# Weight parts moved from GpSimd to VectorE, and the expert loop reordered, in a Hyena + MoE layer

**Trace summary.** The page is one execution under the profiler, slowest core; times in us unless marked ns, Lnnn a source line. Parts: engine busy times, 40 slices in busy tenths (PEclk is TensorE's granted clock), DMA queues, the critical chain, the costliest instruction groups (busy, mean ns, idle before and its releaser), DMA issues. The chain is left out here.

```text
span 1127.7 us, 16367 instructions
## 1 busy us (share of the span) xinstructions
PE 933.6 (83%) x5597; PEld 477.4 (42%) x5597; DVE 904.5 (80%) x1274; ACT 741.0 (66%) x1372; POOL 264.7 (23%) x551
## 2 busy tenths in 40 slices
PE   4889997287899999999999999999999994237840
PEld 2689796142333333333333333333333332135630
DVE  5876676577799999999999999999999964754636
ACT  4742432456788888888888888888888883306741
POOL 1400000247352112122111111111111111517660
PEclk9989999589999999999999999999999997557985
DMA  6123030122112212212212212211211114202214
GB/s 156 52 64 116 1 78 1 52 113 90 33 32 42 47 33 52 55 34 51 55 35 50 54 35 51 54 36 40 46 35 30 18 18 99 80 9 52 46 43 113
DMA packets 74474, 59.16 MB, mean 52 GB/s; under 512 B 50127, under 2 KB 66679, under 8 KB 71799
## 3 DMA queue, kind: packets, MB, share of 16 engines
q1 hardware_dynamic: 69084, 52.74, 19.1%
q0 software_dynamic: 2080, 4.20, 1.6%
q10 hardware_dynamic: 3228, 1.18, 0.6%
HBM read 33.58 MB, written 10.49 MB: 39 GB/s over the span
## 5 line engine op out<-in xcount | busy, mean ns | idle before, releaser
L1374 DVE TENSOR_REDUCE at_maxes<-ps_m 128x1 f32<-128x1024 f32 x512 | 604.0, 1210 | 44.5 <-PE ps_m L1452 39.2
L1329 ACT ACTIVATE at_prob<-ps_s 128x512 f32<-128x512 f32 x1008 | 520.6, 605 | 110.9 <-PE ps_s L1437 110.8
L1452 PE MATMUL ps_m<-so_k,so_q 64*128 64x512 f32 x1024 | 408.2, 465 | 5.1 <-DVEq L1406 4.2
L1437 PE MATMUL ps_s<-so_q,so_k 64*128 64x512 f32 x1008 | 368.3, 444 | 26.3 <-ACT at_prob L1329 11.8
L1437 PEld LDWEIGHTS ps_s<-so_q,so_k 64*128 64x128 f32 x1008 | 167.1, 184 | 320.4 <-ACT at_prob L1329 296.9
L1468 PE MATMUL ps_o<-at_prob,so_v 128*32 128x512 f32 x2048 | 273.6, 606 | 0.0
L1452 PEld LDWEIGHTS ps_m<-so_k,so_q 64*128 64x128 f32 x1024 | 169.5, 185 | 49.3 <-DVE at_maxes L1374 29.4
L1251 POOL TENSOR_TENSOR so_neg_parts<-at_neg,at_zeros 128x4 fp32r<-128x4 f32 x64 | 12.9, 202 | 508.2 <-DVE at_neg L1380 508.2
L1468 PEld LDWEIGHTS ps_o<-at_prob,so_v 128*32 128x32 f32 x2048 | 40.3, 108 | 65.1 <-ACT at_prob L1329 44.9
L455 ACT ACTIVATE hy_buf_b<-hy_ps 128x512 f32<-128x512 f32 x24 | 18.1, 752 | 52.3 <-PE hy_ps L699 34.0
L1394 DVE RECIPROCAL at_den<-at_whole 64x64 f32<-64x64 f32 x64 | 35.1, 548 | 21.1 <-POOL at_whole L1260 19.3
(11 more groups left out here) (324 smaller groups left out, 1096.2 us busy)
## 6 DMA issues: line engine op xcount, KB each, us to landing
at_groups<-at_o_out SPq DMA_DIRECT2D x256, 32.0 KB, 2.1
so_k<-scr_k SPq DMA_DIRECT2D x30, 256.0 KB
so_q<-scr_q SPq DMA_DIRECT2D x60, 128.0 KB
so_q<-at_neg_T SPq DMA_DIRECT2D x256, 1.0 KB
hy_m_fwd<-in_c_fwd_dram SPq DMA_DIRECT2D x1, 2112.0 KB, 7.9
hy_m_inv_i<-in_c_inv_dram SPq DMA_DIRECT2D x1, 2112.0 KB, 8.2
hy_spec_re<-hy_spec_re SPq DMA_DIRECT2D x2, 1056.0 KB, 7.1
hy_spec_im<-hy_spec_im SPq DMA_DIRECT2D x2, 1056.0 KB, 11.8
```

The costliest lines, as they stand in the source:

```text
L1329: act.activation(prob[n % 3][:, BANK * j:BANK * (j + 1)], score_bank(n * CHUNK + j), ACT.Exp)\
L1374: dve.tensor_reduce(maxes[:, t % NT, half:half + 1], ps_m[:, half, :], AX.X, ALU.max).then_inc(max_done, 1)
L1437: pe.matmul(score_bank(at), k_op[b][0:TILE_ROWS, P * k:P * (k + 1)], q_op[b][0:TILE_ROWS, BANK * c:BANK * (c + 1)], start=True, stop=True)\
L1452: ins = pe.matmul(ps_m[:, c // 2, BANK * (c % 2):BANK * (c % 2 + 1)], q_op[h % G][rows, P * i:P * (i + 1)], k_op[h % G][rows, BANK * c:BAN ...
```

**Old kernel.**

| what | us |
|---|---|
| median of the runs | 1128.18 |
| the profiled execution's own time | 1129.53 |
| its span on the core | 1127.7 |
| VectorE's routing chain in the expert stage, first operation to ex_before_tile (L1923) | 967.92 to 986.54 |
| PE's list of rows (L2118), first to last start | 998.99 to 1005.92 |
| VectorE's last at_unit (L1956) starts; its next operation (L1961) starts | 1002.36; 1006.36 |
| first product of experts 0 to 3 on PE (L2055) starts | 1018.61, 1027.57, 1036.41, 1044.45 |
| the same of expert 4 | 1052.48 |
| one ex_hid_lo (L1996) on VectorE, mean | 0.701 |
| granted TensorE clock, 980 to 1000; 1020 to 1040; 1040 to 1060 | 0.50; 0.82; 1.00 |
| first read-back (L1796) issued; VectorE starts on the first quarter | 1100.25; 1103.84 |

**Computes.**

```python
probs = softmax(x @ wr)                       # x: 2048 x 128, wr: 128 x 8 experts
top1 = argmax(probs); top2 = argmax(logits without top1)
loc1 = cumsum(m1) - 1; loc2 = cumsum(m2) - 1 + m1.sum(0)   # place in the expert, 512 places each
buf[top1, s1] = x; buf[top2, s2] = x          # 8 experts x 512 rows x 128
h = relu(einsum('ecd,edf->ecf', buf, w1) + b1)             # 512 hidden values
y = (einsum('ecf,efd->ecd', h, w2) + b2) * 0.8
moe = g1 * y[top1, s1] + g2 * y[top2, s2]
out = x + layernorm(x' + moe)                 # x' is the residual of the block
```

**Modification.**

- The low parts of the weights of experts 2 to 7 are made by VectorE: two experts while PE makes the list of rows, two after the gates, two behind the first and second expert. GpSimd's fetches wait for the pair whose buffer they overwrite.
- ScalarE calls Exp once on a zero at the end of the stage before.
- The rows of expert e+1 are split ahead of the relu of expert e; PE turns the rows of e+2 ahead of the w1 product of e+1, and turns the results of e-1 ahead of the w2 product of e. ScalarE takes the result of e-1 in step e (before: e-2), VectorE copies the rows of e-2 at the end of step e (before: e-3, ahead of the differences).
- Of the four full relu values of an expert VectorE makes the last, ahead of its difference.
- Results are scattered to row 16 p + i of the scratch instead of 128 i + p, so that each partition reads back four neighbouring rows per quarter. The target list costs three more small operations, one of them ahead of the list of sources.

```diff
@@ attention_output, ScalarE
+            act.activation(ro.warm[:, 1:2], ro.warm[:, 0:1], ACT.Exp)
@@ experts, SyncE
-                    of = scr["back"][L * w:L * (w + 1), :].rearrange("(i p) d -> p i d", p=P)
+                    of = scr["back"][L * w:L * (w + 1), :].rearrange("(p i) d -> p i d", p=P)
@@ experts, GpSimd
-            for e in range(2, NE):
-                pool.wait_ge(w_hi_ready, e - 1)
-                ew.pool_lo(pool, e, ew.unsplit(e, er)).then_inc(w_lo_ready, 1)
             def fetch(e):
+                if e % 2 == 0:
+                    pool.wait_ge(w_lo_ready, e // 2 + 1)
...
-            pool.wait_ge(w_lo_ready, NE - 2)
@@ experts, ScalarE
-                    act.activation(hid[f], ps_h[:, f, :], ACT.Relu, bias=bias)
+                    if f < FT - 1:
+                        act.activation(hid[f], ps_h[:, f, :], ACT.Relu, bias=bias)
...
+            upper_rows(0)
             for e in range(NE):
-                upper_rows(e)
-                if e >= 2:
-                    take_y(e - 2)
+                if e + 1 < NE:
+                    upper_rows(e + 1)
                 hidden(e)
-            take_y(NE - 2)
+                if e:
+                    take_y(e - 1)
             take_y(NE - 1)
@@ experts, VectorE
+            def weights_lo(e):
+                dve.wait_ge(w_hi_ready, e - 1)
+                ew.lo_of(dve, e, ew.unsplit(e, er)).then_inc(w_lo_ready, 1)
+
+            weights_lo(2)
+            weights_lo(3)
             dve.wait_ge(list_mm, 1)
             link(dve.tensor_copy(found[:, :], ps_t[:, 0:n]))
+            link(dve.scalar_tensor_tensor(out=place_of[:, :], in0=found[:, :], scalar=float(NT), in1=ps_t[:, n:2 * n],
+                                          op0=ALU.mult, op1=ALU.add))
...
+                    if f == FT - 1:
+                        link(dve.tensor_scalar(hid[f], ps_h[:, f, :], ro.b1_T[:, e * FT + f:e * FT + f + 1], 0.0,
+                                               ALU.add, ALU.max))
                     dve.tensor_tensor(hid_lo[e % 2][f], hid[f], hid_hi[e % 2][f].bitcast(F32),
                                       ALU.subtract).then_inc(lo_ready, 1)
...
+            weights_lo(4)
+            weights_lo(5)
+            lower_rows(0)
             for e in range(NE):
-                lower_rows(e)
-                if e >= 3:
-                    take_rows(e - 3)
+                if e + 1 < NE:
+                    lower_rows(e + 1)
                 lows(e)
-            for e in range(NE - 3, NE):
+                if e < 2:
+                    weights_lo(6 + e)
+                else:
+                    take_rows(e - 2)
+            for e in range(NE - 2, NE):
                 take_rows(e)
@@ experts, PE
+                    if e and f == FT - 1:
+                        pe.wait_ge(lo_ready, e * FT)
...
             turn_rows(0)
+            turn_rows(1)
             hidden(0)
-            turn_rows(1)
             for e in range(NE):
+                if e + 2 < NE:
+                    turn_rows(e + 2)
                 if e + 1 < NE:
                     hidden(e + 1)
-                if e + 2 < NE:
-                    turn_rows(e + 2)
-                second(e)
                 if e:
                     turn_y(e - 1)
+                second(e)
             turn_y(NE - 1)
```

More of the change, by code:

```diff
@@ L1294, in beside @@
                 if u in (7, 8):
-                    ew.pool_lo(pool, u - 7, ew.raw[u - 7])
+                    ew.lo_of(pool, u - 7, ew.raw[u - 7])
                 if u == 9:
@@ L1521, in __init__ @@
         self.g2 = sb("g2", [P, 1])
+        self.warm = sb("warm", [P, 2])
         self.be2 = sb("be2", [P, 1])
@@ L1565, in attention_output @@
         wr_zeroed = sem("wr_zeroed")
+        warm_zeroed = sem("warm_zeroed")
         logits_T_ready = sem("logits_T_ready")
@@ L1588, in _ @@
         def _(pool):
+            pool.memset(ro.warm[:, 0:1], 0.0).then_inc(warm_zeroed, 1)
             pool.memset(wr[:, NE:32], 0.0).then_inc(wr_zeroed, 1)
@@ L1597, in _ @@
             act.activation(ro.b2_T[:, :], ps[:, 1, NE * FT:NE * FT + NE], ACT.Copy)
+            act.wait_ge(warm_zeroed, 1)
+            act.activation(ro.warm[:, 1:2], ro.warm[:, 0:1], ACT.Exp)
         @block.vector
@@ L1685, in scalar_hi, with lo_of @@
         return act.activation(w2[:, :, :], raw[1], ACT.Copy)
-    def pool_lo(self, pool, e, raw):
+    def lo_of(self, eng, e, raw):
         for k, all_of in ((0, (slice(None),) * 2), (1, (slice(None),) * 3)):
             hi, lo = self.part[e]["hi"][k][all_of], self.part[e]["lo"][k][all_of]
-            ins = pool.tensor_tensor(lo, raw[k], hi.bitcast(F32), ALU.subtract)
+            ins = eng.tensor_tensor(lo, raw[k], hi.bitcast(F32), ALU.subtract)
         return ins
@@ L1744, in experts @@
         found = sb("found", [P, N_SLOT_COL])
+        place_of = sb("place_of", [P, N_SLOT_COL])
+        spare = sb("spare", [P, N_SLOT_COL])
         second_of = sb("second_of", [P, N_SLOT_COL])
@@ L1924, in _ @@
                               ALU.subtract).then_inc(counts_ready, 1)
+            dve.tensor_scalar(spare[:, :], ro.spare, float(NT - 1), None, ALU.add)
             link(dve.tensor_scalar(tile_of[:, :], ro.row[:, :], ro.row[:, 0:1], 1.0 / P, ALU.subtract, ALU.mult))
@@ L1958, in _ @@
                                       of.to_broadcast([P, NT // 4, P]), ALU.is_equal).then_inc(unit_ready, 1)
+            def weights_lo(e):
[3 more added lines that the diff above has]
+            weights_lo(3)
             dve.wait_ge(list_mm, 1)
             link(dve.tensor_copy(found[:, :], ps_t[:, 0:n]))
+            link(dve.scalar_tensor_tensor(out=place_of[:, :], in0=found[:, :], scalar=float(NT), in1=ps_t[:, n:2 * n],
+                                          op0=ALU.mult, op1=ALU.add))
             link(dve.scalar_tensor_tensor(out=found[:, :], in0=ps_t[:, n:2 * n], scalar=float(P), in1=found[:, :],
                                           op0=ALU.mult, op1=ALU.add))
-            dve.scalar_tensor_tensor(out=empty[:, :], in0=found[:, :], scalar=0.5, in1=ro.spare, op0=ALU.is_lt, op1=ALU.mult)
+            dve.scalar_tensor_tensor(out=empty[:, :], in0=found[:, :], scalar=0.5, in1=spare[:, :], op0=ALU.is_lt, op1=ALU.mult)
             link(dve.tensor_scalar(second_of[:, :], found[:, :], L + 0.5, -float(L), ALU.is_ge, ALU.mult))
@@ L1967, in _ @@
             dve.tensor_scalar(source[:, :], second_of[:, :], 1.0, 0.0, ALU.subtract, ALU.max).then_inc(source_ready, 1)
-            dve.scalar_tensor_tensor(out=target[:, :], in0=empty[:, :], scalar=-1.0, in1=found[:, :],
+            link(dve.tensor_scalar(found[:, :], found[:, :], L + 0.5, float(L - NT), ALU.is_ge, ALU.mult))
+            link(dve.tensor_tensor(found[:, :], found[:, :], place_of[:, :], ALU.add))
+            dve.scalar_tensor_tensor(out=target[:, :], in0=empty[:, :], scalar=-float(NT), in1=found[:, :],
                                      op0=ALU.add, op1=ALU.add).then_inc(target_ready, 1)
@@ L1983, in lower_rows @@
             def lower_rows(e):
+                if e:
+                    dve.wait_ge(h_lo_ready, e)
                 dve.wait_ge(h_hi_ready, e + 1)
```

**Outcome.** The edit saved 1.4% of the run time.

| | before | after |
|---|---|---|
| median of four runs, us | 1128.32 (1127.71 to 1130.03) | 1112.26 (1110.75 to 1116.46) |
| ratio, with 95% interval | | 0.9861 (0.9832 to 0.9890) |
| the profiled execution's own time; its span | 1129.53; 1127.7 | 1112.72; 1110.6 |

What follows compares the result with a forecast made beforehand. VectorE's routing chain, then GpSimd's indirect DMAs, then the read-back were taken to bound the last 160 us. Savings of 10.8 + 8.5 + 1.5 = 20.8 us gave 1107.4 us; the forecast was 1107.2, between 1102.5 and 1112.5.

Steps and rivals of the forecast that it cites:

- The main cause: Routing chain on VectorE: without GpSimd's low weight parts its operations run faster, so the fetches start about 10.8 us sooner.
- the first four subtractions: VectorE's gap of 3.3 us behind at_unit: four low weight parts of about 0.65 us each fit in free.
- The second cause: Expert loop: with rows split a step ahead, GpSimd hardly waits for result rows, giving back about 8.5 of 9.4 us.
- The floor of 81.0 us: GpSimd's 32 fetches and 32 scatters: 63.1 us busy plus 17.9 issuing, which the loop cannot beat.
- The relu on VectorE: Expert loop: no saving of its own booked; eight relus of 0.81 us appear only in the case of a slower kernel.
- The read-back: Behind the last scatter: runs of 2 KB instead of 512 B save about 1.5 us, then VectorE bounds as before.
- The mild miss: Expert loop: a step of 7.2 us, GpSimd waits some 4 us again, kernel 1111 us; no separate chance given.
- the other end: GpSimd not to blame; twelve low parts and eight relus lengthen VectorE's path and each step: about 1141 us; chance of slower 0.03.

**Why the prediction was right in two causes, wrong in the third and too high in its sum.**

**The main cause: GpSimd's subtractions had slowed VectorE's routing chain. Right.** The prediction let the fetches start 10.8 us sooner. Of these 10.4 were to come from VectorE's operations, slow beside GpSimd's subtractions of weights (one of 128x128 took 1.25 us, alone 0.29), 0.6 from the Exp that ScalarE calls a stage ahead, less 0.2 for a longer list. Measured from the first routing operation to the first fetch: 40.50 us before, 29.53 after, so 10.97. With only those subtractions put back on GpSimd the stretch took 40.09 us, the same operation 1.25 us, and the kernel 1121.4 us instead of 1112.26. So 10.56 us are the subtractions', and 0.41 the rest, as forecast: in the traces VectorE's wait for the Exp fell from 0.99 to 0.38 us, and the list took 0.19 longer.

The Trainium skill states the mechanism: by "SBUF — State Buffer", section "SBUF: two separate sides", a VectorE operation with two inputs in SBUF, or one in a mode that uses two ports, and a GpSimd operation that reads SBUF need the same pair of ports, and whichever starts first holds it for its whole length. This case's trace agrees: an element-wise operation with two inputs and a 128x128 result took 1.25 us beside GpSimd's operations of 1.27, and a reduction of 128x128 values, with one input, took 0.29 beside the same operations. But two inputs are not the whole condition. The four copies in the running sums, with one input each, took 1.12 to 1.17 us instead of 0.17 to 0.23, and that is 3.8 of the 4.9 us that the running sums gave back; three of the four sums behind them, with two inputs, were not slowed (0.34 to 0.39 us before, 0.35 to 0.40 after). No run here shows which mode the copies ran in.

That VectorE could do the first four subtractions for nothing, in the gap while PE makes its list of rows, was right too: 2.49 us of work, and 0.89 us of wait left.

**The second cause: GpSimd waited for result rows. Right, with the floor set too low.** The prediction saw that GpSimd's 64 indirect DMAs bound the loop as soon as rows come early enough, and that the faster step as such is worth nothing beyond that. So it was: the step fell from 8.03 to 6.40 us, PE was busy throughout, and the stretch from first fetch to last scatter shrank by 7.7 us, not by the 13 us that eight steps of 1.63 us less would give. With the old order of the loop put back it took 93.4 us and GpSimd waited 12.8 us. The term was sized at 8.5 of the 9.4 us of waiting. The floor of 81.0 us summed the busy times and the issue gaps of the profile, but four gaps before a scatter had been booked as waits and lack their 0.30 us of issue each; with those 1.2 us and fetches that took 0.5 us more in all, the loop took 82.77.

**The relu on VectorE: counted as harmless, and it was.** With all relus back on ScalarE the step stayed at 6.40 us and the kernel took 1111.17 us. It shifts work between two engines that both have slack beside PE, in a loop that GpSimd bounds.

**The read-back: wrong.** This is the step that failed. The prediction held that runs of 2 KB instead of 512 B would bring the second quarter 1.5 us sooner. It came 0.71 us later (7.17 us after the first issue instead of 6.46), and the end of the kernel lost 0.74 us. The prediction looked at the length of a run and not at where the next one lies: in the new layout a quarter is 128 runs, one every 8 KB, where before it was one block of 256 KB. With the old addresses alone put back the end behind the last scatter took 28.61 us instead of 29.55, and the median read-back landed in 4.7 us instead of 5.7; with runs of 2 KB out of one block they were 28.23 and 3.8 us. Why the spacing costs time stays open. The size was wrong as well: VectorE needs 2.3 us for the first quarter before it can use the second, and in the kernel before it then waited only 0.56 us, so a second quarter that lands 1.5 us sooner could give back no more than that by itself. Even the best layout tried gained 0.6 us over the kernel before (28.23 against 28.81).

**The sum.** 20.8 us were forecast, which makes 1107.4 us (the forecast said 1107.2), and 17.1 measured between the profiled spans. Of the 3.7 missing, 2.2 are the read-back (1.5 hoped for, 0.74 lost), 0.8 the loop's floor, 0.8 a later arrival at the routing chain, and 0.2 came back from the chain. That later arrival isn't shown to be the change's. It was there ahead of the first changed instruction (the early Exp, at 965.24): ScalarE's ao_zn, still in the stage before the experts, starts at 958.87 instead of 957.40. And in the five altered kernels run here, whose work up to that point is that of the changed kernel, it lay anywhere from 964.76 to 968.72 us, and the kernel before had 967.92. The measured median, 1112.26 us, lies at the upper edge of the range given (1112.5). The mild miss that was named, a step of 7.2 us that makes GpSimd wait again, did not happen, while the other end, a VectorE overloaded by the added work, was ruled out by its 5.45 us of work in a step of 6.40.

**What to carry to other kernels.**

When an operation takes four times as long as its twin of the same shape, look at what another engine does in that moment before looking at the operation: moving 15.8 us of subtractions off GpSimd made VectorE's chain 10.6 us shorter, and four of the twelve fitted into a gap on VectorE for nothing. Before speeding up a loop, add up the engine with the longest fixed queue, issue gaps included: it is the floor, and work balanced below it (here the relu) buys nothing. Before counting on longer runs in a transfer, ask how far apart they lie, and how long anybody really waits for its end: here 2 KB runs spaced by 8 KB lost 0.7 us, and at most 0.56 was there to be won at the second quarter.

**What the runs showed of the hardware that had not been expected.**

Eight reads of 256 KB took longer in runs of 2 KB spaced by 8 KB (median 5.6 to 5.7 us to landing in three of four runs, 4.7 in the fourth) than in runs of 512 B out of one block (4.7 to 4.8), while runs of 2 KB out of one block took 3.8. Windows of the changed kernel show that the rate isn't low throughout, but falls in the middle (last column, GB/s); in the kernel before it stayed between 223 and 331 from 1101.25 to 1108.25.

```profile
1085.39:1086.39 1.00, 0.00 (x0) 0.00 (x0) 0.00 (x0) 0.00 (x0) 0.00 (x0) 0.50 0.96 350
1086.39:1087.39 1.00, 0.00 (x0) 0.00 (x0) 0.93 (x4) 0.00 (x0) 0.00 (x0) 0.50 0.78 238
1087.39:1088.39 1.00, 0.00 (x0) 0.00 (x0) 0.96 (x4) 0.00 (x0) 0.00 (x0) 0.50 0.52 145
1088.39:1089.39 1.00, 0.00 (x0) 0.00 (x0) 0.38 (x2) 0.00 (x0) 0.00 (x0) 0.50 0.89 262
```

Why it falls there was not found out.

GpSimd's fetches, 0.94 us each as a rule, took up to 1.31 us in the changed kernel; the one at 1000.97 ran beside VectorE's subtractions, which start at 1000.17. In the kernel before two fetches took 1.40 us and a scatter 1.47, each begun within 0.1 us of the start of a subtraction on VectorE (1039.98 beside 1039.88, for one). That the two engines slow each other in this direction too would fit this, but no run tested it; all fetches together took 0.5 us more after the change than before.
